# Recommender tower on one core: the widest fold as an accumulating DMA from GpSimd

## The chip, the cores and the metric

The kernel runs on one core of a Trainium2 chip. The metric is the time of one execution on the device, in microseconds (us), lower is better. Inputs and outputs are those of the reference, all in fp32.

## The reference, cut to what matters

`E` is the embedding lookup (32 fields of width 32, for a batch of 1024). Two layers multiply every pair of field and map elementwise, contract with a filter, apply relu; their maps are summed over the width and go with 16 dense values through a small network.

```python
def _cin_forward(inputs, filters):
    x0 = inputs
    prev = inputs
    outs = []
    for W in filters:                      # (1, 32*32, 128), then (1, 32*128, 128)
        z = jnp.einsum('bhd,bmd->bhmd', x0, prev)
        b, h, m, d = z.shape
        z = z.reshape(b, h * m, d)
        cur = jnp.einsum('bpd,pn->bnd', z, W[0])
        cur = jax.nn.relu(cur)
        prev = cur
        outs.append(cur)
    result = jnp.concatenate(outs, axis=1)
    return jnp.sum(result, axis=-1)
...
h = jnp.concatenate([z, dense_ctx], axis=1)
h = jnp.maximum(h @ W_top1 + b_top1, 0.0)
h = jnp.maximum(h @ W_top2 + b_top2, 0.0)
y = h @ W_top3
```

## The kernel before, in words

The work is 64 groups (`GROUPS`): 8 batch tiles of 128 rows, each with 8 groups of 4 of the 32 columns of the width. One such column of one batch tile is a tile, `j` from 0 to 3; tiles 0 and 1 are the first duo of a group, 2 and 3 the second, so there are 128 duos, and a group has 8 steps, 4 for each duo.

For the second layer TensorE makes, for each tile, the products of its 128 maps with the filters of 4 fields at a time (`fill`, three fp32r matmuls of 512 columns into one PSUM bank `inner`). A bank holds 4 blocks of 128 columns, one for each field, and each block has to be scaled by that field's value (one number per partition) and summed over all 32 fields. For each tile the first 16 fields go to ScalarE, which writes each scaled block into a place of its own in `scaled` (L498; 16 blocks of 128 columns, 2048 elements per partition and tile); the other 16 go to VectorE, which scales a block and adds it into the first of these places (L670, the chain: 32 steps for a duo). Then GpSimd folds the 16 blocks of both tiles of a duo: `fold_duo` adds the upper half to the lower, 1024 columns per tile onto 1024, then 512, then 256 (L373), and the last 128 onto 128 goes to `total` (L379). VectorE applies relu to `total` and adds it up one group later (`pool_total`, L641 and L645, and `pool_group`, L653).

`scaled` has room for two duos only. Before ScalarE's first fill of a duo it waits for the semaphore `folded`, which must show that the duo two before has been folded:

```python
if i == 0 and positive(G * DUOS + (duo - 1)):
    act.wait_ge(folded, (G * DUOS + (duo - 1)) * FOLDS)
```

TensorE in turn waits for ScalarE (`fill_scaled`, two banks) and VectorE (`chain_added`, four banks) before it overwrites a bank. Between the fills of group G stand, on every engine, the steps that prepare group G + 1: the field values are written to DRAM and read back in repeated layouts by SyncE (`spread_group`, L322 to L334: two stores of 64 KB, then `repeated` and five pieces of `pairs`, 256 KB each), VectorE makes the pairs (L614, L618), TensorE contracts them (L746), ScalarE and VectorE take the maps (L453, L623, L632).

GpSimd works its queue strictly in order. At the start it issues 48 of the 256 gathers (an indirect DMA of 128 rows of 128 bytes, L359). Then for each of the 128 duos: wait for ScalarE's fills and VectorE's chain, four folds, two gathers (as long as there are any: for the first 104 duos), and once in 8 groups `fold_pooled` (L386, L389). Every order here is that of the program text; nothing is reordered by a scheduler. After the last group the network on top runs on TensorE (L852, L857, L864); before the second half of it TensorE transposes the sums of the last batch tiles (`turn_half(1)`, L757), which needs the last fold and VectorE's `pool_group` behind it.

Of the kernel before, what the change touches and what calls it, by code (L numbers as in the profile page):

```python
# [26 lines left out]
BATCH, FIELDS, WIDTH, MAPS = 1024, 32, 32, 128  # L27
# [4 lines left out]
GROUPS_OF_BT = WIDTH // TILES  # L32
# [14 lines left out]
DUOS = TILES // 2  # L47
S_FILLS = V_FILLS = FILLS // 2
# [1 line left out]
S_RING, V_RING = 2, 4  # L50
RING = S_RING + V_RING
V_ADDS = V_FILLS * UNIT_H * 2
FOLDS = 4

PAIRS_AFTER, CONTRACT_AFTER = [0, 2], [4, 4, 5, 5, 6]
REPEAT_AFTER = [0, 2]
# [16 lines left out]

def pairs_made(G, t):

# [13 lines left out]
def dlrm_tower(nc, dense, ids, tables, w_top1, b_top1, w_top2, b_top2, w_top3, filter0, filter1, out):  # L89
    fp32, fp32r, int32 = mybir.dt.float32, mybir.dt.float32r, mybir.dt.int32  # L90
    ALU, ACT, AX = mybir.AluOpType, mybir.ActivationFunctionType, mybir.AxisListType

    with ExitStack() as ctx:
# [6 lines left out]
        def sem(name):  # L100
            return ctx.enter_context(nc.semaphore(name))
# [35 lines left out]
        scaled = sb("scaled", [P, 2, 2, S_FILLS * COLS])  # L137
        total = sb("total", [P, 2, COLS])
# [71 lines left out]
        chain_added = sem("chain_added")  # L210
        fill_scaled = sem("fill_scaled")
        folded = sem("folded")
        pooled_folded = sem("pooled_folded")
        total_added = sem("total_added")
        pooled1_added = sem("pooled1_added")
# [129 lines left out]
        @block.gpsimd  # L345
        def _(pool):
            nc.gpsimd.memset(identity[:, :], 1.0).then_inc(identity_blank, 1)
            pool.wait_ge(identity_blank, 1)
            nc.gpsimd.affine_select(out=identity[:, :], in_=identity[:, :], compare_op=ALU.is_equal,
                                    fill=0.0, base=0, pattern=[[-1, P]],  # L350
                                    channel_multiplier=1).then_inc(identity_ready, 1)

            def gather(bt, f):
                if bt == 1 and f == 0:
                    pool.wait_ge(ids_loaded, 16)
                if bt and f == 0:

                    pool.wait_ge(rows_gathered, bt * (16 * FIELDS))
                pool.indirect_dma_start(embedded[:, f, bt * WIDTH:(bt + 1) * WIDTH], None, tables[f][:, :],  # L359
                                        bass.IndirectOffsetOnAxis(ap=ids_all[:, bt, f:f + 1], axis=0)  # L360
                                        ).then_inc(rows_gathered, 16)

            def fold_duo(bt, g, duo):

                G = bt * GROUPS_OF_BT + g
                before = (G * DUOS + duo) * FOLDS
                tiles = scaled[:, duo, :, :]
                pool.wait_ge(fill_scaled, (G * DUOS + duo + 1) * (2 * S_FILLS))
                pool.wait_ge(chain_added, (G * DUOS + duo + 1) * V_ADDS)
                for n, width in enumerate((1024, 512, 256)):  # L370
                    if n:
                        pool.wait_ge(folded, before + n)
                    nc.gpsimd.tensor_tensor(tiles[:, :, 0:width], tiles[:, :, 0:width], tiles[:, :, width:2 * width],  # L373
                                            ALU.add).then_inc(folded, 1)
                pool.wait_ge(folded, before + 3)
                if positive(G - 1):
                    pool.wait_ge(total_added, (G - 1) * TILES)
                here = total[:, g % 2, duo * 2 * MAPS:(duo + 1) * 2 * MAPS].rearrange("p (j n) -> p j n", j=2)
                nc.gpsimd.tensor_tensor(here, tiles[:, :, 0:MAPS], tiles[:, :, MAPS:2 * MAPS],  # L379
                                        ALU.add).then_inc(folded, 1)  # L380

            def fold_pooled(bt):

                wide = pooled0_wide[:, bt * COLS:(bt + 1) * COLS]
                pool.wait_ge(pooled0_added, (bt + 1) * GROUPS_OF_BT + 1)
                nc.gpsimd.tensor_tensor(wide[:, 0:HALF], wide[:, 0:HALF], wide[:, HALF:COLS],  # L386
                                        ALU.add).then_inc(pooled_folded, 1)
                pool.wait_ge(pooled_folded, 2 * bt + 1)
                nc.gpsimd.tensor_tensor(pooled0[:, bt * P:(bt + 1) * P], wide[:, 0:P], wide[:, P:2 * P],  # L389
                                        ALU.add).then_inc(pooled_folded, 1)  # L390

            pool.wait_ge(first_ids_loaded, 16)
            rows = [(bt, f) for bt in range(BATCH_TILES) for f in range(FIELDS)]
            for n, (bt, f) in enumerate(rows[:FIELDS + AHEAD]):
                gather(bt, f)
                if n == DENSE_WANTED:
                    nc.gpsimd.memset(early_t[0:1, 0:1], 0.0).then_inc(dense_wanted, 1)
            for n in range(GROUPS * DUOS):
                fold_duo(n // (GROUPS_OF_BT * DUOS), n // DUOS % GROUPS_OF_BT, n % DUOS)
                first = FIELDS + AHEAD + n * GATHERS  # L400
                for bt, f in rows[first:first + GATHERS]:
                    gather(bt, f)
                bt, left = n // (GROUPS_OF_BT * DUOS), -(n + 1) % (GROUPS_OF_BT * DUOS)
                if left == 1:
                    fold_pooled(bt)
# [511 lines left out]
```

## Time and profile before

| | |
|---|---|
| median of 3 runs | 1769.7 us (1769.18 to 1769.96) |
| the profiled execution, its own time | 1770.05 us |
| its span in the profile | 1768.3 us |
| busy: TensorE, VectorE, ScalarE, GpSimd | 1717.1, 1493.7, 1297.6, 1431.4 us |
| granted TensorE clock | 1.00 over the span (2.4 GHz) |
| moved by DMA | 115.79 MB, mean 65 GB/s |

The span is the time from the first to the last recorded instruction; the execution's own time is 1.75 us longer. A group of the steady part takes some 26 us. Matmuls overlap in the rows (a matmul row of 0.39 us starts every 0.23 us), so that TensorE's busy time is the union of them. In a timeline a row with xN is N instructions of one line merged: start, length of the whole, and in brackets the idle time of the engine before it with what ended it. The issuing of a DMA is not counted as busy time of SyncE or ScalarE, but a gather's work on GpSimd has a row.

### The profile page before, as it was taken

To read this page: it belongs to the slowest core of one execution; us is meant where nothing else is said; L and a number is where in the kernel's file an instruction comes from. 1 tells how busy PE (TensorE), PEld (TensorE's weight loads), DVE (VectorE), ACT (ScalarE), POOL (GpSimd) and SP (SyncE) were. 2 spreads that over 40 slices of the span, in tenths; PEclk is the share of its full clock that TensorE was granted. 3 is DMA by queue.
4 is the path that set the end of the run, shared out by engine and by line. 5 is a ranking of instruction groups with operands and counts; after the bars stand their busy time and mean duration, and the time that the engine had idled before them with its cause. 6 is when DMAs were issued, how large, how long until landed. Compare 5 with 4: busy or idle time off the path is not lost.

```text
span 1768.3 us, 34526 instructions
## 1 busy us (share of the span) xinstructions
PE 1717.1 (97%) x6911; PEld 1286.7 (73%) x6911; DVE 1493.7 (84%) x4779; ACT 1297.6 (73%) x4579; POOL 1431.4 (81%) x791
## 2 busy tenths in 40 slices
PE   0899999999999999999999999999999999999999
PEld 0577777777777777777777777777777777777774
DVE  2688898898888888889888888888888988888883
ACT  2477787777777778778777777777877777777774
POOL 7488888888888888888888888888888886776764
PEclk9999999999999999999999999999999999999999
DMA  4212211221221221222122122122122212212200
GB/s 101 84 47 76 79 59 62 79 73 48 80 80 44 77 79 49 72 79 65 56 80 77 44 80 79 44 77 79 52 68 80 65 55 77 77 40 76 77 1 0
DMA packets 87282, 115.79 MB, mean 65 GB/s; under 512 B 15752, under 2 KB 37576, under 8 KB 87257
## 3 DMA queue, kind: packets, MB, share of 16 engines
q1 hardware_dynamic: 78777, 110.80, 19.7%
q0 software_dynamic: 8192, 4.21, 1.4%
q10 hardware_dynamic: 288, 0.52, 0.1%
q14 instruction: 19, 0.16, 0.0%
q8 instruction: 6, 0.10, 0.0%
HBM read 107.22 MB, written 8.26 MB: 65 GB/s over the span
## 4 chain that ended last, share of the span: by engine, by line
PE 97%; SPq 2%; DMA 0%; DVE 0%; issue 0%; ACT 0%
PE inner L801 27%; PE inner L803 27%; PE inner L802 27%; PE maps_sum L746 12%; SPq L241 1%; PE maps_sum L741 1%; PE inner L864 1%; PE inner L783 1%; PE inner L857 0%; PE inner L852 0%; PE maps_sum L730 0%; SPq L246 0%; DMA dense_in<-in_dense_ctx 0%; SPq L255 0%; PE inner L793 0%
## 5 line engine op out<-in xcount | busy, mean ns | idle before, releaser
L498 ACT ACTIVATE scaled<-inner,fields 128x128 f32<-128x128 f32 x4096 | 1113.9, 383 | 350.1 <-PE inner L803 326.5
L670 DVE SCALAR_TENSOR_TENSOR scaled<-inner,fields,scaled 128x128 f32<-128x128 f32 x4096 | 1131.5, 342 | 195.4 <-PE inner L803 144.2
L373 POOL TENSOR_TENSOR scaled<-scaled 128x2048 f32<-128x2048 f32 (+2 forms) x384 | 1081.6, 2817 | 233.0 <-DVE scaled L670 207.1
L801 PE MATMUL inner<-filter_high,maps_low 128*128 128x512 f32 x2048 | 864.6, 422 | 1.4 <-DVE maps_low L623 1.4
L803 PE MATMUL inner<-filter_high,maps_high 128*128 128x512 f32 x2048 | 808.4, 395 | 0.0
L802 PE MATMUL inner<-filter_low,maps_high 128*128 128x512 f32 x2048 | 807.1, 394 | 0.0
L801 PEld LDWEIGHTS inner<-filter_high,maps_low 128*128 128x128 f32 x2048 | 385.7, 188 | 126.7 <-issue 25.5
L802 PEld LDWEIGHTS inner<-filter_low,maps_high 128*128 128x128 f32 x2048 | 386.4, 189 | 109.4 <-issue 30.1
L803 PEld LDWEIGHTS inner<-filter_high,maps_high 128*128 128x128 f32 x2048 | 385.4, 188 | 90.5
L359 POOL DMA_INDIRECT embedded<-in_tbl,ids_all x256 | 244.6, 956 | 69.7 <-issue 48.5
L746 PE MATMUL maps_sum<-pairs,filter_sum 128*128 128x512 f32 x512 | 240.4, 592 | 0.0
L614 DVE TENSOR_TENSOR pairs<-pairs,spread 128x1280 f32<-128x1280 f32 x126 | 186.6, 1481 | 0.2 <-issue 0.2
L746 PEld LDWEIGHTS maps_sum<-pairs,filter_sum 128*128 128x128 f32 x512 | 96.7, 189 | 73.2 <-issue 61.4
L379 POOL TENSOR_TENSOR total<-scaled 128x256 f32<-128x256 f32 x128 | 94.8, 740 | 10.0
L470 ACT ACTIVATE last_high<-pairs,last_mask 128x512 fp32r<-128x512 f32 x64 | 46.4, 725 | 37.8 <-DVE pairs L614 35.0
L462 ACT ACTIVATE spread<-repeated 128x256 f32<-128x256 f32 x126 | 55.3, 439 | 0.0
L645 DVE SCALAR_TENSOR_TENSOR spread<-total,spread 128x128 f32<-128x128 f32 x192 | 54.3, 283 | 0.1
L453 ACT ACTIVATE maps_high<-maps_sum 128x512 fp32r<-128x512 f32 x64 | 38.3, 598 | 10.6 <-PE maps_sum L741 3.6
L774 PE MATMUL maps_sum<-identity,dense_in 128*128 128x128 f32 x4 | 1.1, 427 | 45.0 <-DMA dense_in<-in_dense_ctx 45.0
L623 DVE SCALAR_TENSOR_TENSOR maps_low<-maps_sum,maps_high 128x512 fp32r<-128x512 f32 x64 | 43.5, 680 | 1.2 <-ACT maps_high L453 1.2
L618 DVE TENSOR_TENSOR last_pairs<-pairs,last_high 128x512 fp32r<-128x512 f32 x64 | 43.4, 678 | 0.8 <-ACT last_high L470 0.8
L632 DVE SCALAR_TENSOR_TENSOR pooled_wide<-maps_sum,pooled_wide 128x512 f32 (+1 forms) x64 | 43.5, 679 | 0.0
(75 smaller groups left out, 309.2 us busy)
## 6 DMA issues: line engine op xcount, KB each, us to landing
pairs<-wrapped_fields SPq DMA_DIRECT2D x313, 256.0 KB, 4.4
repeated<-wrapped_fields SPq DMA_DIRECT2D x63, 256.0 KB, 2.9
wrapped_fields<-early_t SPq DMA_DIRECT2D x126, 64.0 KB
embedded<-in_tbl,ids_all POOLq DMA_INDIRECT x256
top<-in_W_top SPq DMA_DIRECT2D x2, 256.0 KB, 2.9
top<-in_W_top SPq DMA_DIRECT2D x1, 512.0 KB, 4.5
pairs<-wrapped_fields ACTq DMA_DIRECT2D x2, 256.0 KB, 4.9
ids_all<-in_ids SPq DMA_DIRECT2D x1, 112.0 KB, 2.3
```

Source lines behind the costliest of these rows:

```text
L359: pool.indirect_dma_start(embedded[:, f, bt * WIDTH:(bt + 1) * WIDTH], None, tables[f][:, :], bass.IndirectOffsetOnAxis(ap=ids_all[:, bt, ...
L373: nc.gpsimd.tensor_tensor(tiles[:, :, 0:width], tiles[:, :, 0:width], tiles[:, :, width:2 * width], ALU.add).then_inc(folded, 1)
L379: nc.gpsimd.tensor_tensor(here, tiles[:, :, 0:MAPS], tiles[:, :, MAPS:2 * MAPS], ALU.add).then_inc(folded, 1)
L462: nc.scalar.activation(repeated_half, repeated[:, par, half * HALF:(half + 1) * HALF], ACT.Copy).then_inc(repeated_copied, 1)
L498: last = nc.scalar.activation(scaled[:, duo, a, at:at + MAPS], s_banks[a][:, c * MAPS:(c + 1) * MAPS], ACT.Copy, scale=fields[:, par, j, i ...
L614: nc.vector.tensor_tensor(blocks, blocks, again, ALU.mult).then_inc(pairs_ready, 1)
L645: nc.vector.scalar_tensor_tensor(out=group_sum, in0=tile, scalar=0.0, in1=group_sum, op0=ALU.max, op1=ALU.add).then_inc(total_added, 1)
L670: nc.vector.scalar_tensor_tensor(out=acc, in0=v_banks[step % 2 * 2 + a][:, c * MAPS:(c + 1) * MAPS], scalar=fields[:, par, duo * 2 + a, h: ...
L746: nc.tensor.matmul(maps_sum[:, :], filter0_sum[:, t, :], pairs[:, par, t, :], start=(t == 0), stop=False).then_inc(block_contracted, 1)
L801: nc.tensor.matmul(y[:, :], low, filter1_high[:, cols], start=True, stop=False)
L802: nc.tensor.matmul(y[:, :], high, filter1_low[:, cols], start=False, stop=False)
L803: nc.tensor.matmul(y[:, :], high, filter1_high[:, cols], start=False, stop=True).then_inc(inner_ready, 1)
```

## The change

The first of the four folds of a duo, 1024 columns onto 1024 for both tiles, is no longer a `tensor_tensor` of GpSimd. `halve_duo` makes the same waits as `fold_duo` did and then issues a DMA from GpSimd's queue that reads the upper half of both tiles, adds it to the lower half (`accum_op=ALU.add`) in place, and increments the new semaphore `halved` by 16 when all has landed. The two gathers follow behind the issue, and only then `fold_duo`, which waits for `halved` and does the three folds that are left. `FOLDS` goes from 4 to 3, and with it the counts for which ScalarE and VectorE wait. Nothing is changed on another engine.

```diff
-FOLDS = 4
+
+FOLDS = 3
...
+        halved = sem("halved")
...
-            def fold_duo(bt, g, duo):
-
-                G = bt * GROUPS_OF_BT + g
-                before = (G * DUOS + duo) * FOLDS
+            def halve_duo(n):
+
+                tiles = scaled[:, n % DUOS, :, :]
+                pool.wait_ge(fill_scaled, (n + 1) * (2 * S_FILLS))
+                pool.wait_ge(chain_added, (n + 1) * V_ADDS)
+                pool.dma_start(tiles[:, :, 0:1024], tiles[:, :, 1024:2048], accum_op=ALU.add).then_inc(halved, 16)
+
+            def fold_duo(n):
+
+                G, duo = n // DUOS, n % DUOS
                 tiles = scaled[:, duo, :, :]
-                pool.wait_ge(fill_scaled, (G * DUOS + duo + 1) * (2 * S_FILLS))
-                pool.wait_ge(chain_added, (G * DUOS + duo + 1) * V_ADDS)
-                for n, width in enumerate((1024, 512, 256)):
-                    if n:
-                        pool.wait_ge(folded, before + n)
+                pool.wait_ge(halved, (n + 1) * 16)
+                for k, width in enumerate((512, 256)):
+                    if k:
+                        pool.wait_ge(folded, n * FOLDS + k)
                     nc.gpsimd.tensor_tensor(tiles[:, :, 0:width], tiles[:, :, 0:width], tiles[:, :, width:2 * width],
                                             ALU.add).then_inc(folded, 1)
-                pool.wait_ge(folded, before + 3)
+                pool.wait_ge(folded, n * FOLDS + 2)
                 if positive(G - 1):
                     pool.wait_ge(total_added, (G - 1) * TILES)
-                here = total[:, g % 2, duo * 2 * MAPS:(duo + 1) * 2 * MAPS].rearrange("p (j n) -> p j n", j=2)
+                here = total[:, G % 2, duo * 2 * MAPS:(duo + 1) * 2 * MAPS].rearrange("p (j n) -> p j n", j=2)
...
             for n in range(GROUPS * DUOS):
-                fold_duo(n // (GROUPS_OF_BT * DUOS), n // DUOS % GROUPS_OF_BT, n % DUOS)
+                halve_duo(n)
                 first = FIELDS + AHEAD + n * GATHERS
                 for bt, f in rows[first:first + GATHERS]:
                     gather(bt, f)
+                fold_duo(n)
```

GpSimd, duos 8 and 9 (counted from 0), with the gathers at which the table of the next batch tile begins. Before:

```order
L373 TENSOR_TENSOR scaled<-scaled 128x2x1024 [waits chain_added,fill_scaled]
L373 TENSOR_TENSOR scaled<-scaled 128x2x512 [waits folded]
L373 TENSOR_TENSOR scaled<-scaled 128x2x256 [waits folded]
L379 TENSOR_TENSOR total<-scaled 128x256 [waits total_added,folded]
L359 DMA embedded<-in_tbl,ids_all 128x32 [waits rows_gathered]
L359 DMA embedded<-in_tbl,ids_all 128x32
L373 TENSOR_TENSOR scaled<-scaled 128x2x1024 [waits chain_added,fill_scaled]
```

The same place of the change:

```order
L370 DMA scaled<-scaled 128x2x1024 [waits chain_added,fill_scaled]
L361 DMA embedded<-in_tbl,ids_all 128x32 [waits rows_gathered]
L361 DMA embedded<-in_tbl,ids_all 128x32
L380 TENSOR_TENSOR scaled<-scaled 128x2x512 [waits halved]
L380 TENSOR_TENSOR scaled<-scaled 128x2x256 [waits folded]
L386 TENSOR_TENSOR total<-scaled 128x256 [waits total_added,folded]
L370 DMA scaled<-scaled 128x2x1024 [waits chain_added,fill_scaled]
```

The fold of 1024 columns has become a DMA at the same place and with the same waits, the gathers stand ahead of the folds that are left, and these wait for `halved`.

GpSimd, the last two duos, where no gathers are left. Before:

```order
L379 TENSOR_TENSOR total<-scaled 128x256 [waits total_added,folded]
L386 TENSOR_TENSOR pooled_wide<-pooled_wide 128x256 [waits pooled0_added]
L389 TENSOR_TENSOR pooled<-pooled_wide 128x128 [waits pooled_folded]
L373 TENSOR_TENSOR scaled<-scaled 128x2x1024 [waits chain_added,fill_scaled]
L373 TENSOR_TENSOR scaled<-scaled 128x2x512 [waits folded]
L373 TENSOR_TENSOR scaled<-scaled 128x2x256 [waits folded]
L379 TENSOR_TENSOR total<-scaled 128x256 [waits total_added,folded]
```

The same place of the change:

```order
L386 TENSOR_TENSOR total<-scaled 128x256 [waits total_added,folded]
L393 TENSOR_TENSOR pooled_wide<-pooled_wide 128x256 [waits pooled0_added]
L396 TENSOR_TENSOR pooled<-pooled_wide 128x128 [waits pooled_folded]
L370 DMA scaled<-scaled 128x2x1024 [waits chain_added,fill_scaled]
L380 TENSOR_TENSOR scaled<-scaled 128x2x512 [waits halved]
L380 TENSOR_TENSOR scaled<-scaled 128x2x256 [waits folded]
L386 TENSOR_TENSOR total<-scaled 128x256 [waits total_added,folded]
```

Here the fold waits directly behind the DMA's issue; nothing stands between.

## Rows read from the trace of the kernel before

**Rows 1.** The page, part 1: engine, busy us, share of the span, instructions
```profile
PE 1717.1 (97%) x6911; PEld 1286.7 (73%) x6911; DVE 1493.7 (84%) x4779; ACT 1297.6 (73%) x4579; POOL 1431.4 (81%) x791
```

**Rows 2.** The page, part 4, the chain that ended last, by engine
```profile
PE 97%; SPq 2%; DMA 0%; DVE 0%; issue 0%; ACT 0%
```

**Rows 3.** Table of waits: who waited for whom, us in total, times, longest
```profile
PE maps_sum L774 <- DMA dense_in<-in_dense_ctx: 45.0, 1, 45.0
...
PEld inner L801 <- ACT scaled L498: 14.8, 62, 0.2
```

**Rows 4.** Timeline of VectorE, 1449 to 1480 us: start, length, instructions
```profile
1450.77 1.90 DVE L670 SCALAR_TENSOR_TENSOR scaled<-inner,fields,scaled 128x128 f32<-128x128 f32 x7 [0.26 <-PE inner L803]
...
1462.76 2.15 DVE L670 SCALAR_TENSOR_TENSOR scaled<-inner,fields,scaled 128x128 f32<-128x128 f32 x8
```

**Rows 5.** Timeline of GpSimd, 1449 to 1480 us
```profile
1452.82 8.48 POOL L373 TENSOR_TENSOR scaled<-scaled 128x2048 f32<-128x2048 f32 x3 [4.27 <-DVE scaled L670]
1461.38 0.74 POOL L379 TENSOR_TENSOR total<-scaled 128x256 f32<-128x256 f32 x1
1465.06 8.75 POOL L373 TENSOR_TENSOR scaled<-scaled 128x2048 f32<-128x2048 f32 x3 [2.93 <-DVE scaled L670]
1473.88 0.74 POOL L379 TENSOR_TENSOR total<-scaled 128x256 f32<-128x256 f32 x1
```

**Rows 6.** Timeline of ScalarE, 1449 to 1480 us
```profile
1451.38 2.18 ACT L498 ACTIVATE scaled<-inner,fields 128x128 f32<-128x128 f32 x8 [0.61 <-PE inner L803]
...
1463.50 2.16 ACT L498 ACTIVATE scaled<-inner,fields 128x128 f32<-128x128 f32 x8
1467.15 2.18 ACT L498 ACTIVATE scaled<-inner,fields 128x128 f32<-128x128 f32 x8 [1.49 <-PE inner L803]
...
1477.47 2.18 ACT L498 ACTIVATE scaled<-inner,fields 128x128 f32<-128x128 f32 x8 [0.61 <-PE inner L803]
```

**Rows 7.** Groups of GpSimd by line and shape: busy us, mean ns, idle before
```profile
L373 POOL TENSOR_TENSOR scaled<-scaled 128x2048 f32<-128x2048 f32 x128 | 608.7, 4755 | 212.9 <-DVE scaled L670 207.1 <-ACT scaled L498 5.8
...
L359 POOL DMA_INDIRECT embedded<-in_tbl,ids_all x256 | 244.6, 956 | 69.7 <-issue 48.5 <-DMA embedded<-in_tbl,ids_all 3.4 <-DVE scaled L670 3.2
...
L379 POOL TENSOR_TENSOR total<-scaled 128x256 f32<-128x256 f32 x128 | 94.8, 740 | 10.0
```

**Rows 8.** Line 670 on VectorE: duration ns min/median/max, first and last start
```profile
L670 DVE SCALAR_TENSOR_TENSOR scaled<-inner,fields,scaled x4096: 331/341/353, 70.7 to 1735.9; 128x128 f32<-128x128 f32 x196
```

**Rows 9.** DMA view: queues (packets, MB, share of 16 engines), issues (KB, us to landing)
```profile
q1 hardware_dynamic: 78777, 110.80, 19.7%
q0 software_dynamic: 8192, 4.21, 1.4%
...
pairs<-wrapped_fields SPq DMA_DIRECT2D x313, 256.0 KB, 4.4
repeated<-wrapped_fields SPq DMA_DIRECT2D x63, 256.0 KB, 2.9
```

**Rows 10.** Timeline of SyncE's DMA issues, 1448 to 1480 us
```profile
1464.92 0.61 SPq L334 DMA_DIRECT2D pairs<-wrapped_fields  x1
```

**Rows 11.** Timeline of all engines at the end, 1730 to 1750 us
```profile
1734.31 1.90 DVE L670 SCALAR_TENSOR_TENSOR scaled<-inner,fields,scaled 128x128 f32<-128x128 f32 x7 [0.25 <-PE inner L803]
...
1744.74 0.72 POOL L379 TENSOR_TENSOR total<-scaled 128x256 f32<-128x256 f32 x1
...
1746.89 0.29 DVE L653 TENSOR_TENSOR filter_full<-spread,filter_full 128x128 f32<-128x128 f32 x1
...
1747.41 0.14 PEld L757 LDWEIGHTS spread<-identity,filter_full 128*128 128x128 f32 x1 [0.24 <-DVE filter_full L653]
```

## The prediction

> **What bounds the kernel now.** I read the busy shares first, then the chain that ended last, then the table of waits, then the timelines of one group. TensorE is busy for 97% of the span and GpSimd for 81% [rows 1], and 97% of the last chain lies on TensorE [rows 2]: the reader is to see that GpSimd, long as its work is, never ends a wait there. In the table of waits TensorE has one long stop, 45.0 us for a transfer at the start, and its weight loads stood 14.8 us in all behind ScalarE, 62 times 0.2 us [rows 3]; no row has it wait for anything that leads to a fold. So what GpSimd saves is worth nothing by itself. What can matter is the time from the end of a duo's chain on VectorE to the end of its last fold, because ScalarE may not refill the half of `scaled` before that.
>
> That latency and its slack, from one group without gathers. The two chains of VectorE end at 1450.77 + 1.90 = 1452.67 us (the second duo of a group) and at 1462.76 + 2.15 = 1464.91 us (the first duo of the next) [rows 4]. GpSimd starts 0.15 us behind each and ends its last fold at 1461.38 + 0.74 = 1462.12 us and 1473.88 + 0.74 = 1474.62 us [rows 5]: 9.45 and 9.71 us behind the chain. ScalarE starts a first duo at 1451.38 us, the second at 1463.50 us and the next group's first at 1477.47 us, so a group takes 26.09 us [rows 6].
>
> - First duo: 1474.62 to 1477.47 us leaves 2.85 us. The loop is start of ScalarE, end of VectorE's chain (1464.91 - 1451.38 = 13.53 us), folds, next start of ScalarE. VectorE runs through its first duo almost without a gap, and its chain can't begin before ScalarE's first two fills, so I take 13.53 us as rigid. Then the folds may take 26.09 - 13.53 = **12.56 us**, whatever the other engines have in reserve; beyond it each group becomes longer by the excess.
> - Second duo: 1462.12 to 1463.50 us leaves 1.38 us, and ScalarE stands 1.49 us for TensorE behind that step [rows 6], which it could give up: 9.45 + 1.38 + 1.49 = 12.3 us.
>
> **Removed.** 128 adds of 2048 elements per partition at 4.755 us, 608.7 us of GpSimd [rows 7]. No wait of TensorE hangs on them: 0 us. Their other possible cost, a slower VectorE beside them, isn't to be seen: the 4096 chain steps of VectorE lie between 331 and 353 ns, fold running or not [rows 8]. Also 0.
>
> **Added.** 128 issues on GpSimd's queue, each of a transfer that adds 1 MB (128 x 2 x 1024 values of 4 bytes) to another 1 MB in place, and a wait for its landing ahead of the remaining folds. Behind the landing stand the folds of 1024 and 512 elements, 8.75 - 4.755 = 4.0 us with a gap, then 0.08 and 0.74 us for the last [rows 5, 7]: 4.8 us. With T for issue to landing the new latency is 0.15 + T + 4.8 us, and it passes the 12.56 us once **T is over 7.6 us**.
>
> **Moved.** The two gathers of a duo (two times 0.956 us and some 0.3 us between, 2.5 us [rows 7]) now stand between the issue and the wait. Under a T above 2.5 us they cost nothing; if T were below, they would set the start of the folds, still earlier than before. At the first gather of a batch tile GpSimd also waits for the tile before, whose rows were asked for some 13 us earlier: 0. After 104 of the 128 duos no gathers are left.
>
> **T**, which the trace doesn't show. Ordinary transfers first: q1 moved 110.80 MB in 19.7% of 16 engines' span [rows 9], that is 0.197 x 1768.3 x 16 / 110.80 = 50.3 engine-us per MB, or 3.3 us for 1.05 MB over 16 engines. The load of `repeated` (256 KB) lands after 2.9 us, of which 0.8 us is moving by this rate, so 2.1 us are fixed.
> - Lower bound, an add at the price of a copy: 2.1 + 3.3 = 5.4 us.
> - Middle: the engines must fetch both operands, twice the data in: 2.1 + 6.6 = 8.7 us. Beside it run the pair loads, whose last is issued at 1464.92 us, the very end of the first duo's chain [rows 10]. What such company costs is seen on them: 4.4 us against 2.9 for a transfer of the same size [rows 9]. I take half of that 1.5 us, since about half of the loads have landed by then: **9.4 us** for the first duo, 8.7 for the second.
> - Upper bound, two reads and a write that don't overlap, and all of the company: 2.1 + 9.9 + 1.5 = 13.5 us.
>
> I take the middle, because an add in place has two operands to bring in, and in the copies of this trace reading and writing evidently run together.
>
> **Sum.** First duo: 0.15 + 9.4 + 4.8 = 14.35 us, 1.79 us over the limit, in 63 groups (each but the last is followed by another): 113 us. The second duo's 0.15 + 8.7 + 4.8 = 13.65 us is 1.35 us over its own 12.3; this is the same delay seen from the other buffer and not added. GpSimd's own order gives nearly the same: both latencies one after the other are 28.0 us per group, against 26.09 + 1.79 = 27.88. Tail: the last chain ended at 1736.21 us, the last fold at 1745.46 us, 9.25 us, VectorE followed until 1747.18 us, and TensorE's transpose took its weights at 1747.41 us with nothing lost but an ordinary gap [rows 11]. 13.65 us in its place are 4.4 us more, of which 0.2 are hidden: 4 us. Start: the first fold stands behind the pipeline's filling, 0. Against the profiled execution's 1770.05 us that makes 1770.05 + 113 + 4 = 1887 us; the median of the runs shown, 1769.7, is 0.35 us lower, which changes nothing at this size. **1887 us**, 6.6% slower.
>
> **A rule against my T.** The pair loads and the whole of q1 show only copies [rows 9], and of them my doubling is made. The Trainium skill, "DMA: Bandwidth & Descriptors", section "Anatomy of one DMA — SWDGE (gpsimd) path", gives a transfer issued by GpSimd 2.0 us and 436 KB per us, and "Collectives: The Full Stack", section "The bandwidth ceiling: the fold count and why AG ≠ RS ≠ AR", has a reduce read two operands at half the copy's 31 GB/s per engine. By these an estimate for 64 KB per engine is 2.0 + 4.2 = 6.2 us. That would stay under the 7.6 us and cost no group anything; no row here shows it.
>
> **Rivals.**
> - *The transfer is hidden (no change).* Place: the wait for the landing. Price: none as long as T stays under 7.6 us in the first duo. For it: the DMA engines are busy with q1 for 19.7% of the span only [rows 9], and the fastest price by rows is 5.4 us. Against it: the pair loads are under way just then. With T = 5.4 us the tail's latency is 10.35 us, 1.1 us more and 0.2 hidden, so 1771 us; with 7 us, 1772.5. The page's estimate above is this case. Chance 0.2.
> - *The add is much dearer than two reads.* The upper bound, 13.5 us: 18.45 us of latency, 5.9 us over in 63 groups, and 8 us in the tail: 1770 + 371 + 8 = 2149 us; the issue itself may also hold GpSimd longer than the 0.956 us of a gather. For it: GpSimd's queue q0 moved 4.21 MB in 1.4%, 94 engine-us per MB, nearly twice as dear as q1 [rows 9], though in rows of 128 bytes. Against it: contiguous rows of 4 KB here. Chance 0.2 for T over 12 us.
> - *Faster.* TensorE's weight loads lose 14.8 us to ScalarE; if a quieter GpSimd let ScalarE finish sooner, up to that much would come back, 1755 us. Against it: the two share no wait. It needs T under 7.6 us as well. Chance 0.03.
> - *The change doesn't do what it says.* The order of GpSimd's instructions shows 128 such issues, each ahead of its gathers; what isn't sure is only how one issue is cut up. It is inside the second rival.
>
> **How the numbers follow.** Forecast, T between 7.7 and 12 us: 0.57, from 1779 us (T of 7.7: 6 us in the groups and 3 in the tail) to 12 us, where 4.4 us in 63 groups and 7 us of tail make 2054. No change 0.2, much dearer 0.2, faster 0.03. A measurement of this kernel tells 0.2% (3.5 us) from no change. The range reaches from 1768 us to 2100 us, which leaves out about 0.03 below and some 0.13 above; the forecast's own range is 1779 to 2054. Faster 0.03, same 0.2, slower 0.77.
>
> **What would show it.** Right: GpSimd's busy time falls by about 600 us and yet waits of GpSimd for its own transfer appear, some 6 us each after the gathers; ScalarE's first fill of a duo has idle time ended by GpSimd's last fold; TensorE waits for ScalarE or VectorE once per group, and a group takes 27.9 us; the landing is near 9 us, longer in the first duo than in the second. My limit of 12.56 us is wrong if groups lengthen with a latency below it, or don't above it. T is wrong if the landing row says so: under 7.6 us the first rival holds, above 12 the second. If groups lengthen while no fill waits for a fold, the cause is another, for instance pair loads that land late beside the new transfers.

## The result, and the profile after

The change takes 1935.07 us (median of 4 runs, 1931.98 to 1939.54) against 1769.83 us (4 runs), a ratio of 1.0936 with a 95% interval of 1.0915 to 1.0958: 165 us slower. The forecast was 1887 us, range 1768 to 2100. The profiled execution took 1939.54 us, its span is 1937.8 us.

The page of the change: busy times, the chain that ended last by engine and by line, and two groups of GpSimd. They answer to [rows 1, 2, 7].

```profile
PE 1782.1 (92%) x6911; PEld 1295.5 (67%) x6911; DVE 1496.3 (77%) x4779; ACT 1293.9 (67%) x4579; POOL 1001.8 (52%) x791
...
DMA 37%; POOL 22%; PE 20%; issue 10%; DVE 6%; ACT 5%; ACTq 1%; DVEq 0%; POOLq 0%
...
L380 POOL TENSOR_TENSOR scaled<-scaled 128x1024 f32<-128x1024 f32 (+1 forms) x256 | 473.3, 1849 | 672.8 <-DMA scaled<-scaled 662.7
...
L370 POOL DMA_DIRECT2D scaled<-scaled x128 | 166.6, 1301 | 140.4 <-DVE scaled L678 90.8
```

GpSimd is relieved of 430 us, and TensorE's share of the last chain falls from 97% to 20%: the transfer (37%) and GpSimd's folds behind it (22%) are now what the end hangs on. 128 transfers are issued, as the change says, and an issue holds GpSimd for 1.3 us, 166.6 us in all. That is the main reason why GpSimd's busy time fell by 430 us and not by the 600 us or so that the prediction gave as a sign: it had counted no time for the issues.

The table of waits of the change (who waited for whom, us in total, times, longest), which answers to [rows 3]:

```profile
POOL scaled L380 <- DMA scaled<-scaled: 662.7, 127, 9.4
...
PEld inner L809 <- ACT scaled L506: 163.8, 146, 2.9
...
ACT scaled L506 <- POOL total L386: 159.7, 74, 3.9
```

The second row was 14.8 us before; the third did not exist. The handing over can be followed in one group, here on GpSimd, ScalarE and VectorE, with what answers to [rows 4 to 6]. Timeline of GpSimd:

```profile
1616.94 1.19 POOL L370 DMA_DIRECT2D scaled<-scaled  x1
1624.80 3.77 POOL L380 TENSOR_TENSOR scaled<-scaled 128x1024 f32<-128x1024 f32 x2 [6.67 <-DMA scaled<-scaled]
1628.65 0.75 POOL L386 TENSOR_TENSOR total<-scaled 128x256 f32<-128x256 f32 x1
1631.43 1.20 POOL L370 DMA_DIRECT2D scaled<-scaled  x1 [2.04 <-DVE scaled L678]
1640.74 3.78 POOL L380 TENSOR_TENSOR scaled<-scaled 128x1024 f32<-128x1024 f32 x2 [8.11 <-DMA scaled<-scaled]
1644.60 0.74 POOL L386 TENSOR_TENSOR total<-scaled 128x256 f32<-128x256 f32 x1
```

Timeline of ScalarE, the starts of two first duos, and of VectorE, the end of the chain between them:

```profile
1617.33 2.17 ACT L506 ACTIVATE scaled<-inner,fields 128x128 f32<-128x128 f32 x8 [2.97 <-PE inner L811]
...
1645.64 2.17 ACT L506 ACTIVATE scaled<-inner,fields 128x128 f32<-128x128 f32 x8 [3.08 <-POOL total L386]
```

```profile
1628.73 2.15 DVE L678 SCALAR_TENSOR_TENSOR scaled<-inner,fields,scaled 128x128 f32<-128x128 f32 x8
```

The loop of the prediction closes in this group: 13.55 us from ScalarE's start to the end of the chain (1617.33 to 1630.88; 13.53 before), 0.55 to the issue, 9.31 to the start of the folds, 4.60 of folds, 0.30 to ScalarE: 28.31 us, exactly the distance of the two starts. The second duo's transfer is shorter, 1616.94 to 1624.80 us, 7.86 us. Over all groups the medians from issue to the start of the folds are 9.2 us in the first duo and 8.0 us in the second, and from the end of the chain to the last fold 14.4 and 13.3 us.

Landing of the transfer, from its own line (min/median/max), and the queue of the transfers, which answer to [rows 9]:

```profile
DMA to landing us min/median/max: 7.8/8.0/10.5
```

```profile
q0 software_dynamic: 43008, 138.44, 38.1%
```

Not all groups are of 28.3 us. Between the 62 copies of `early` in the loop (one in a group) lie 1748.7 us, 28.67 us per group against 26.09 before; 43 of the 61 single periods lie between 27.6 and 28.7 us, the other 18 between 29.1 and 30.6 us. What such a group has is seen in its windows (us, then busy us with instructions of TensorE, its weight loads, VectorE, ScalarE and GpSimd, the granted TensorE clock, DMA share, GB/s):

```profile
845.00:848.00 3.00, 2.61 (x12) 1.76 (x10) 2.44 (x8) 0.00 (x0) 2.84 (x4) 1.00 0.00 0
848.00:851.00 3.00, 1.62 (x6) 1.01 (x7) 0.57 (x3) 2.88 (x12) 2.40 (x3) 0.97 0.49 87
851.00:854.00 3.00, 3.00 (x9) 2.22 (x8) 3.00 (x9) 1.85 (x8) 0.74 (x1) 0.50 1.10 197
854.00:857.00 3.00, 3.00 (x14) 2.47 (x13) 2.52 (x10) 1.90 (x8) 1.20 (x1) 0.96 0.41 77
```

TensorE stood 1.70 us for ScalarE until 849.31 us, then its granted clock fell to 0.50, the 1.2 GHz level, and came back; in the middle of it 9 matmuls pass in 3 us, not 14. Nothing of the kind is in the trace before, where the clock is 1.00 throughout.

The end, which answers to [rows 11]: GpSimd's last fold stops at 1913.60 us, TensorE stood 5.36 us. The chain had ended at 1898.22 us, but GpSimd was busy with the duo before and with `fold_pooled` until 1901.15 us, so the latency there is 15.4 us against 9.25.

```profile
1896.32 1.90 DVE L678 SCALAR_TENSOR_TENSOR scaled<-inner,fields,scaled 128x128 f32<-128x128 f32 x7 [0.26 <-PE inner L811]
...
1901.17 1.20 POOL L370 DMA_DIRECT2D scaled<-scaled  x1
...
1912.88 0.72 POOL L386 TENSOR_TENSOR total<-scaled 128x256 f32<-128x256 f32 x1
...
1915.38 1.12 PE L765 MATMUL spread<-identity,filter_full 128*128 128x128 f32 x4 [5.36 <-DVE filter_full L661]
```

### The profile page after: what moved, and what is told of

It reads as the page before. It is cut to its first block, busy times and chain, and to the rows that moved or that the text cites. A ratio compares the mean times of both kernels' runs of the same rounds, so it can differ in the third digit from the quotient of the medians.

```text
span 1937.8 us, 34526 instructions
## 1 busy us (share of the span) xinstructions
PE 1782.1 (92%) x6911; PEld 1295.5 (67%) x6911; DVE 1496.3 (77%) x4779; ACT 1293.9 (67%) x4579; POOL 1001.8 (52%) x791
## 3 DMA queue, kind: packets, MB, share of 16 engines
q0 software_dynamic: 43008, 138.44, 38.1%
## 4 chain that ended last, share of the span: by engine, by line
DMA 37%; POOL 22%; PE 20%; issue 10%; DVE 6%; ACT 5%; ACTq 1%; DVEq 0%; POOLq 0%
DMA scaled<-scaled 37%; POOL scaled L380 16%; PE inner L809 6%; DVE scaled L678 6%; PE inner L811 6%; PE inner L810 5%; ACT scaled L506 5%; POOL total L386 3%; POOL embedded L361 2%; PE maps_sum L754 1%; PE inner L872 1%; DVE pairs L622 0%; DMA embedded<-in_tbl,ids_all 0%; DVEq L675 0%; POOL pooled_wide L393 0%
## 5 line engine op out<-in xcount | busy, mean ns | idle before, releaser
L809 PE MATMUL inner<-filter_high,maps_low 128*128 128x512 f32 x2048 | 887.9, 434 | 100.6 <-ACT scaled L506 94.2
L380 POOL TENSOR_TENSOR scaled<-scaled 128x1024 f32<-128x1024 f32 (+1 forms) x256 | 473.3, 1849 | 672.8 <-DMA scaled<-scaled 662.7
L811 PE MATMUL inner<-filter_high,maps_high 128*128 128x512 f32 x2048 | 819.0, 400 | 0.0
L810 PE MATMUL inner<-filter_low,maps_high 128*128 128x512 f32 x2048 | 817.3, 399 | 0.0
L809 PEld LDWEIGHTS inner<-filter_high,maps_low 128*128 128x128 f32 x2048 | 391.3, 191 | 284.1 <-ACT scaled L506 163.8
L810 PEld LDWEIGHTS inner<-filter_low,maps_high 128*128 128x128 f32 x2048 | 392.9, 192 | 103.6 <-issue 28.4
L811 PEld LDWEIGHTS inner<-filter_high,maps_high 128*128 128x128 f32 x2048 | 391.5, 191 | 92.8
L361 POOL DMA_INDIRECT embedded<-in_tbl,ids_all x256 | 259.6, 1014 | 87.3 <-issue 83.6
L370 POOL DMA_DIRECT2D scaled<-scaled x128 | 166.6, 1301 | 140.4 <-DVE scaled L678 90.8
```

The costliest lines, as they stand in the source:

```text
L370: pool.dma_start(tiles[:, :, 0:1024], tiles[:, :, 1024:2048], accum_op=ALU.add).then_inc(halved, 16)
L809: nc.tensor.matmul(y[:, :], low, filter1_high[:, cols], start=True, stop=False)
L810: nc.tensor.matmul(y[:, :], high, filter1_low[:, cols], start=False, stop=False)
L811: nc.tensor.matmul(y[:, :], high, filter1_high[:, cols], start=False, stop=True).then_inc(inner_ready, 1)
```

## The experiments

Eleven kernels ran beside the change; each ratio is to the kernel before, timed beside it on the same chip (its medians: 1769.71, 1769.74 and 1769.85 us).

| kernel | us | ratio, 95% interval | mean group, us | clock |
|---|---|---|---|---|
| the change | 1935.07 | 1.0936 (1.0915 to 1.0958) | 28.67 | 0.983 |
| e_delay | 2030.26 | 1.1461 (1.143 to 1.1491) | 30.17 | 0.963 |
| e_ahead | 1808.47 | 1.0219 (1.0202 to 1.0236) | 26.66 | 0.996 |
| e_traffic | 1777.79 | 1.0044 (1.0027 to 1.0061) | 26.22 | 0.999 |
| e_plain | 1781.66 | 1.0065 (1.0048 to 1.0082) | 26.29 | 1.0 |
| e_behind | 2045.36 | 1.1552 (1.1533 to 1.1571) | 30.45 | 0.972 |
| e_half | 1775.12 | 1.0027 (1.0016 to 1.0039) | 26.17 | 1.0 |
| e_company | 1880.98 | 1.0627 (1.0609 to 1.0644) | 27.77 | 0.997 |
| e_first | 1795.39 | 1.0144 (1.0128 to 1.0159) | 26.51 | 0.996 |
| e_second | 1797.01 | 1.0154 (1.0138 to 1.0169) | 26.55 | 0.999 |
| e_busy | 1910.98 | 1.08 (1.0785 to 1.0815) | 28.23 | 0.998 |
| e_early | 1823.96 | 1.0296 (1.028 to 1.0312) | 26.97 | 0.994 |

The mean group is the time between the first and the last of the loop's 62 copies of `early`, by 61.

**The transfer's traffic, without its latency.**

```diff
-                pool.dma_start(tiles[:, :, 0:1024], tiles[:, :, 1024:2048], accum_op=ALU.add).then_inc(halved, 16)
+                if n:
+                    pool.wait_ge(halved, n * 16)
+                pool.dma_start(spare[:, :, :], filter1_low[:, 0:2048].rearrange("p (a c) -> p a c", a=2).bitcast(fp32),
+                               accum_op=ALU.add).then_inc(halved, 16)
...
-                pool.wait_ge(halved, (n + 1) * 16)
```

> The change's DMA without its latency: the same 1 MB accumulating transfer is issued at the same place, but from filter1_low into a spare buffer, and the folds don't wait for it. Left out: the upper 1024 columns of a tile's blocks are not added. Latency of the first duo: 1.6 us of issue, 2.7 us of gathers and 4.5 us of folds, 9 us. Theory: no group gets longer, 1768 to 1774 us, though the DMA engines are as busy as in the change. Rival (traffic): the pair loads land later and groups lengthen, 1850 us or more.

Measured 1777.79 us. The DMA engines are as busy as in the change (q0 38.3%), and 58 of the 61 periods are of 26.1 us, so the traffic lengthens no ordinary group; three of 27.2 to 30.4 us early in the run make 7.4 of the 8 us, by which the time lies above what was expected. In these a gather starts late, one after 8.06 us and one (at 370.24 us) after 5.14 us, where the program has GpSimd wait for nothing:

```profile
301.78 0.98 POOL L362 DMA_INDIRECT embedded<-in_tbl,ids_all  x1 [8.06 <-issue]
```

The gather shown, the 82nd, is late in the change too, by 6.94 us; why is open. So 157 of the 165 us need the wait.

**The latency, without the traffic.** The kernel before, with the gathers and an idle add ahead of the folds (`low_halves` is a view of filter1_low, `nn` the number of the duo):

```diff
                 pool.wait_ge(chain_added, (G * DUOS + duo + 1) * V_ADDS)
+                first = FIELDS + AHEAD + nn * GATHERS
+                for bt_, f_ in rows[first:first + GATHERS]:
+                    gather(bt_, f_)
+                w = 512 if rows[first:] else 1024
+                if nn:
+                    pool.wait_ge(idled, nn)
+                nc.gpsimd.tensor_tensor(spare[:, :, 0:w], low_halves[:, :, 0:w], low_halves[:, :, 1024:1024 + w],
+                                        ALU.add).then_inc(idled, 1)
```

> The kernel before (all four folds on GpSimd, no accumulating DMA) with 4.8 us put ahead of a duo's folds: the two gathers (2.5 us) and an idle add of 2.4 us into a spare buffer, and where no gathers are left an idle add of 4.8 us. The first duo's latency from the end of the chain to the last fold becomes 9.7 + 4.9 = 14.6 us, what the change has, without any of its DMA traffic. Theory (the latency alone sets the time): groups of 13.55 + 14.6 + 0.3 = 28.5 us, TensorE's granted clock dips as in the change, and 1920 to 1945 us in all. Rival (the added DMA traffic slows loads or engines): about 1770 us, since there is none.

Measured 2030.26 us, with no added DMA. Latency alone makes a loss of this kind, but a larger one than the expected 1920 to 1945 us: the expectation looked at the first duo only. Here the second duo's latency is 14.95 us (in the change 13.3), and it is the one for which ScalarE waits. GpSimd and ScalarE, one group:

```profile
906.55 0.96 POOL L361 DMA_INDIRECT embedded<-in_tbl,ids_all  x1 [2.56 <-DVE scaled L679]
...
920.01 0.72 POOL L391 TENSOR_TENSOR total<-scaled 128x256 f32<-128x256 f32 x1
```

```profile
920.84 3.34 ACT L507 ACTIVATE scaled<-inner,fields 128x128 f32<-128x128 f32 x12 [4.02 <-POOL total L391]
```

The latency is not all of it. From ScalarE's start of a second duo to the end of its chain it takes 15.63 us here (890.15 to 905.78 us), where it takes 14.1 us in e_ahead below. In between TensorE had stood 2.48 us until 891.34 us and then ran at the 1.2 GHz level for a while:

```profile
892.00:895.00 3.00, 2.93 (x8) 2.15 (x7) 2.16 (x8) 2.40 (x10) 2.98 (x3) 0.54 0.05 6
```

15.63 + 14.95 + 0.11 = 30.69 us is the period of this group (ScalarE's starts at 890.15 and 920.84 us); about 1.5 us of it are the clock's.

**Just under the limit.** The same with the gathers alone ahead of the folds (and, after the last gathers, the idle add of 512 columns).

```diff
-                w = 512 if rows[first:] else 1024
-                if nn:
-                    pool.wait_ge(idled, nn)
-                nc.gpsimd.tensor_tensor(spare[:, :, 0:w], low_halves[:, :, 0:w], low_halves[:, :, 1024:1024 + w],
-                                        ALU.add).then_inc(idled, 1)
+                if not rows[first:]:
+                    w, done = 512, nn - (len(rows) - FIELDS - AHEAD) // GATHERS
+                    if done:
+                        pool.wait_ge(idled, done)
+                    nc.gpsimd.tensor_tensor(spare[:, :, 0:w], low_halves[:, :, 0:w], low_halves[:, :, 1024:1024 + w],
+                                            ALU.add).then_inc(idled, 1)
```

> The kernel before with only the two gathers put ahead of a duo's folds (and, where no gathers are left, an idle add of 2.4 us): latency 9.7 + 2.5 = 12.2 us, just under the 26.09 - 13.53 = 12.56 us of the prediction, less the 0.3 us from the last fold to ScalarE's next fill. Theory of a threshold: within 0.3% of before (1769 to 1775 us, of which up to 2.5 us in the tail). Rival (every added us of latency costs a part of itself, or GpSimd's order binds earlier): 1800 us or more.

Measured 1808.47 us, so the expectation missed. As long as there are gathers a group takes 26.55 us, afterwards 26.1. Again ScalarE waits at the second duo:

```profile
909.39 0.73 POOL L392 TENSOR_TENSOR total<-scaled 128x256 f32<-128x256 f32 x1
```

```profile
910.24 4.37 ACT L508 ACTIVATE scaled<-inner,fields 128x128 f32<-128x128 f32 x16 [1.50 <-POOL total L392]
```

```profile
922.46 1.90 DVE L680 SCALAR_TENSOR_TENSOR scaled<-inner,fields,scaled 128x128 f32<-128x128 f32 x7 [0.26 <-PE inner L813]
```

The rows give the reason, a step of my prediction: I let the second duo's folds have 12.3 us, since ScalarE could give up 1.49 us of waiting. But ScalarE's start at 910.24 us is followed by its last fills at 920.28 us and the end of the chain at 924.36 us: from ScalarE's start to the end of the chain it still takes 14.1 us, only 1.1 us less than before (15.26), because TensorE sets the pace there: after its last wait for ScalarE (0.50 us, until 912.46 us) it has no idle row until the chain's end. So this limit is 26.09 - 14.13 - 0.12 (from the fold to ScalarE) = 11.8 us. The gathers make the latency 12.3 us, the idle add 11.9 us. The longer groups make some 23 of the 39 us; three groups of 28.2 to 31.2 us make 12 more, in the first of which the 114th gather starts 5.25 us late (at 512.50 us).

**Which duo.** The kernel before, with the gathers ahead of the folds in one of the two duos (here the second; e_first has `duo == 0` and the other half of the gathers).

```diff
+                if duo == 1:
+                    first = FIELDS + AHEAD + nn * GATHERS
+                    for bt_, f_ in rows[first:first + GATHERS]:
+                        gather(bt_, f_)
...
-                for bt, f in rows[first:first + GATHERS]:
+                for bt, f in rows[first:first + GATHERS] if n % DUOS != 1 else []:
```

> The kernel before with the gathers ahead of the folds in the first duo of a group only. e_ahead and the trace of e_company showed the second duo's loop as the one that binds early. Theory: the first duo bears its 12.3 us of latency (13.55 + 12.3 + 0.3 = 26.1 us), so 1769 to 1773 us. Rival (it was the first duo that cost e_ahead its 39 us): 1795 us or more.

> The kernel before with the gathers ahead of the folds in the second duo only. Theory: its loop is 14.13 us from ScalarE's start to the end of the chain (not less: TensorE, not ScalarE, sets it), plus 12.3 us of latency and 0.12 us to ScalarE, 26.55 us, 0.46 us over in the 52 groups with gathers: 1790 to 1800 us. Rival: 1769 to 1773 us.

e_second: 1797.01 us, groups of 26.55 us while there are gathers, as expected. e_first: 1795.39 us, which by its time is the rival. Its periods, however, are 26.1 us but for eleven of 27 to 30.6 (and one of 26.4), and six of these, of 28.6 to 29.1 us, stand exactly 8 groups apart, where the gather of a new batch tile also waits for the rows of the tile before. In this kernel these had been asked for just ahead, behind the second duo's folds. GpSimd at such a place:

```profile
615.12 0.94 POOL L359 DMA_INDIRECT embedded<-in_tbl,ids_all  x1 [0.30 <-issue]
620.00 0.94 POOL L359 DMA_INDIRECT embedded<-in_tbl,ids_all  x1 [3.94 <-ACT scaled L502]
```

The first duo bears 12.3 us in the ordinary groups; the cost is of another wait, which I had not counted. GpSimd stands 3.8 to 4.4 us ahead of that gather in all six. That it is this wait is read from its place, not tried. The longest period, 30.56 us, has the 114th gather 4.74 us late, as e_ahead has; the rest stay unexplained.

**An add against a copy.**

```diff
-                pool.dma_start(tiles[:, :, 0:1024], tiles[:, :, 1024:2048], accum_op=ALU.add).then_inc(halved, 16)
+                pool.dma_start(spare[:, :, :], tiles[:, :, 1024:2048]).then_inc(halved, 16)
```

> The change with a plain copy of the same 1 MB into a spare buffer in place of the accumulation, waited for in the same way. Left out: the upper 1024 columns are not added. Theory (an add in place costs two reads, 332 ns per row of 4 KB against 166): landing after 8.0 - 2.6 = 5.3 us in the second duo and 6 to 6.7 us in the first, latency under 12 us, so no longer group: 1770 to 1774 us. Rival (a transfer issued by GpSimd is slow in itself): landing near 8 us and 1930 us as in the change.

Landing and queue of the copy:

```profile
spare<-scaled POOLq DMA_DIRECT2D x128, 1024.0 KB, 4.9
...
q0 software_dynamic: 43008, 138.44, 20.2%
```

It lands after 4.9 us instead of 8.0 in the median, and q0 takes 0.202 x 1779.8 x 16 / 138.44 = 41.6 engine-us per MB, in the change 0.381 x 1937.8 x 16 / 138.44 = 85.3, a factor of 2.05. That is the doubling of the prediction. The time, 1781.66 us, is 12 us over before, 0.2 us per group by the means, and above the 1770 to 1774 us expected. The first duo's copy, beside the pair loads, keeps the folds waiting for 7.2 us in the median, not 6 to 6.7, which makes a latency of 12.3 us, just at what the first duo's loop bears (26.09 - 13.55 - 0.30 = 12.24 us); in some groups it is more.

**Half by DMA, half by GpSimd.**

```diff
-                pool.dma_start(tiles[:, :, 0:1024], tiles[:, :, 1024:2048], accum_op=ALU.add).then_inc(halved, 16)
+                pool.dma_start(tiles[:, :, 0:512], tiles[:, :, 1024:1536], accum_op=ALU.add).then_inc(halved, 16)
+                nc.gpsimd.tensor_tensor(tiles[:, :, 512:1024], tiles[:, :, 512:1024], tiles[:, :, 1536:2048],
+                                        ALU.add).then_inc(quartered, 1)
```

> Half of the fold by DMA: the transfer adds 512 of the 1024 columns of each tile (512 KB), and GpSimd adds the other 512 (2.4 us) ahead of its gathers. Theory: landing after 8.0 - 2.65 = 5.4 us alone and 6.5 us beside the pair loads, GpSimd's own work ahead of the wait 1.3 + 0.3 + 2.4 + 2.7 = 6.7 us, so a latency of 6.9 + 4.6 = 11.5 us: under 12.26, no longer group, 1770 to 1774 us. Rival (an accumulating DMA hurts at any size): 1800 us or more.

Landing after 5.2 us, 1775.12 us, 5 us over before and 1 us over what was expected: an accumulating DMA costs little while it is short enough, and brings nothing either.

**Without company.**

```diff
+                cols = COLS if isinstance(G, int) else 64
...
-                    sp.dma_start(pairs[:, par, t, :], rows_of_pair(par, DIST * t, 1, DIST)).then_inc(moved_loaded[par][t], 16)
+                    sp.dma_start(pairs[:, par, t, 0:cols], rows_of_pair(par, DIST * t, 1, DIST, cols)).then_inc(moved_loaded[par][t], 16)
```

> The change with pair loads of an eighth of their bytes in all groups from the second on (64 of 512 columns; the rest of pairs is stale, so the first layer is wrong). Theory: the accumulating DMA of the first duo loses its company and lands after 7.9 us like that of the second: latency 0.15 + 7.9 + 4.75 = 12.8 us, groups of 13.55 + 12.8 + 0.3 = 26.65 us, 0.56 us over 26.09 in 63 groups, with shorter stalls of TensorE no or few dips of its clock: 1805 to 1825 us. Rival (the pair loads don't matter to the transfer): 1925 us or more.

1880.98 us, not 1805 to 1825: the company costs 54 us, with the dips of the clock that go with it (0.997 against 0.983), but the rest is more than expected. The first duo's transfer does land after 8 us. Then the second duo's loop binds:

```profile
900.52 1.32 POOL L371 DMA_DIRECT2D scaled<-scaled  x1 [2.22 <-DVE scaled L679]
...
912.41 1.05 POOL L387 TENSOR_TENSOR total<-scaled 128x256 f32<-128x256 f32 x1
```

```profile
913.58 4.37 ACT L507 ACTIVATE scaled<-inner,fields 128x128 f32<-128x128 f32 x16 [2.60 <-POOL total L387]
```

The chain of that second duo had ended at 899.95 us (13.5 us of latency), the next one ends at 925.81 + 1.90 = 927.71 us, 14.13 us behind ScalarE's start. 14.13 + 13.5 + 0.12 = 27.75 us, the period of 46 of its 61 groups, within 0.15 us.

**The gathers back behind the folds.**

```diff
                 halve_duo(n)
+                fold_duo(n)
                 first = FIELDS + AHEAD + n * GATHERS
                 for bt, f in rows[first:first + GATHERS]:
                     gather(bt, f)
-                fold_duo(n)
```

> The change with the two gathers behind the folds, as before, not behind the issue. Theory: in the 104 duos with gathers GpSimd's own order now binds, since nothing runs under the transfer: per group both latencies and four gathers, 14.5 + 12.9 + 5.3 = 32.7 us against 28.7, in 52 groups, 4.0 x 52 = 208 us more than the change: about 2140 us. Rival (only the buffer loop counts, gathers sit beside it): within 1% of the change, 1925 to 1950 us.

2045.36 us, 110 us over the change: the order of GpSimd binds, as expected, but the expectation (208 us) was nearly twice too high. It had put both latencies and all gathers end to end with the company in; but nothing is lost here between a chain's end and an issue, as the chain has long ended when GpSimd comes to it, and a transfer takes 8.1 us in the median of both duos, not 9.3 in the first. In GpSimd's rows nothing is left between the end of the gathers (914.26 us) and the next issue:

```profile
898.76 1.38 POOL L370 DMA_DIRECT2D scaled<-scaled  x1
906.87 3.78 POOL L380 TENSOR_TENSOR scaled<-scaled 128x1024 f32<-128x1024 f32 x2 [6.73 <-DMA scaled<-scaled]
...
913.27 0.99 POOL L361 DMA_INDIRECT embedded<-in_tbl,ids_all  x1 [0.30 <-issue]
914.22 1.41 POOL L370 DMA_DIRECT2D scaled<-scaled  x1
```

**TensorE's stops filled.**

```diff
+                    if more2 and step == 1:
+                        pe.wait_ge(pooled0_added, G + 2)
+                        for _ in range(5):
+                            nc.tensor.matmul(maps_sum[:, :], filter1_high[:, 0:P], filter1_high[:, 0:COLS], start=True,
+                                             stop=True)
```

> The change, and in the second step of each group (where TensorE stands about 1.6 us for ScalarE) five idle matmuls of 512 columns, 1.2 us, into the bank of maps_sum, whose content is dead there. Theory: the groups of 30 us of the change come from dips of the granted clock to 0.5 that follow TensorE's stops; with the stops filled the dips go, all groups take 27.9 to 28.3 us, and the time is 1885 to 1905 us. Rival (the dips don't come from the stops, or don't cost): 1930 us or more, since the matmuls bring nothing.

1910.98 us: 24 us less than the change by doing 310 matmuls more. The windows of the change and of this kernel over the same 400 us (columns as above):

```profile
500.00:900.00 400.00, 378.32 (x1481) 277.82 (x1480) 320.55 (x1034) 277.13 (x991) 220.51 (x172) 0.98 0.59 135
```

```profile
500.00:900.00 400.00, 397.45 (x1586) 292.07 (x1585) 327.30 (x1056) 284.75 (x1014) 224.37 (x175) 1.00 0.60 137
```

The clock stays at 1.00 and hardly a group is over 29 us. The gain is less than the theory had asked for (30 to 50 us), so part of the loss had other causes; two groups between 98 and 158 us take near 30 us even here.

**The transfer issued earlier.**

```diff
-                pool.wait_ge(chain_added, (n + 1) * V_ADDS)
-                pool.dma_start(tiles[:, :, 0:1024], tiles[:, :, 1024:2048], accum_op=ALU.add).then_inc(halved, 16)
+                pool.dma_start(tiles[:, :, MAPS:1024], tiles[:, :, 1024 + MAPS:2048], accum_op=ALU.add).then_inc(halved, 16)
...
+                pool.wait_ge(chain_added, (n + 1) * V_ADDS)
+                nc.gpsimd.tensor_tensor(tiles[:, :, 0:MAPS], tiles[:, :, 0:MAPS], tiles[:, :, 1024:1024 + MAPS],
+                                        ALU.add).then_inc(quartered, 1)
```

> The change with the transfer issued as soon as ScalarE's fills of the duo are done, 2.9 us (first duo) and 1.9 us (second) ahead of the end of VectorE's chain; it leaves out the block into which VectorE adds (128 of 1024 columns), which GpSimd adds itself after the chain (0.5 us). Theory: counted from the end of the chain the transfer of the first duo lands after 0.55 + 8.4 - 2.9 = 6.1 us, of the second after 5.7 us, the latencies are 10.7 and 10.3 us, both under their limits: 1770 to 1780 us. Rival (the cost is of the DMA's load, not of its latency): 1900 us or more.

1823.96 us: two thirds of the loss are gone, not all, as 1770 to 1780 us would have meant. The wait of ScalarE for the fold falls from 159.7 to 71.7 us. But the transfer of the first duo now runs with all of the pair loads, not with half:

```profile
904.82 1.31 POOL L370 DMA_DIRECT2D scaled<-scaled  x1
...
912.18 3.79 POOL L384 TENSOR_TENSOR scaled<-scaled 128x1024 f32<-128x1024 f32 x2 [2.62 <-DMA scaled<-scaled]
...
916.71 1.33 POOL L370 DMA_DIRECT2D scaled<-scaled  x1
...
927.22 3.78 POOL L384 TENSOR_TENSOR scaled<-scaled 128x1024 f32<-128x1024 f32 x2 [5.75 <-DMA scaled<-scaled]
```

7.36 and 10.51 us with two times 4.6 us of folds are 27.1 us in GpSimd's order without a gap (the issues at 904.82 and 916.71 us follow straight on a fold), more than 26.09. What was won at the end of the chain was lost to contention and to GpSimd's own order.

## Why the forecast held where it did, and where it failed, point by point

- **TensorE bounds, and GpSimd's relief is worth nothing**: held. e_traffic, e_plain and e_half all relieve GpSimd and none is faster.
- **The loss goes through the latency from chain to last fold, not through traffic**: shown from both sides, by e_traffic (traffic without wait, 8 us) and by e_delay (wait without traffic, 260 us).
- **The limit of the first duo, 12.56 us**: 13.55 us of the loop stayed rigid in the change. Two hand-overs were missing in it: 0.55 us, not 0.15, from the chain to an issue, and 0.30 us from the last fold to ScalarE. Together 0.85 us, against 0.15 counted, so that the transfer may take 26.09 - 13.55 - 0.55 - 0.30 - 4.60 = 7.1 us, not 7.6.
- **The limit of the second duo, 12.3 us**: failed. It is 11.8 us, since I took all of ScalarE's idle time for slack and TensorE's pace let only 1.1 us of it go (e_ahead, e_second, e_company). In the change itself the first duo's loop is the longer one, so the error didn't reach the time; without the pair loads it would have (27.77 us per group, not 26.65).
- **T**: taken 9.4 and 8.7 us, measured 9.31 and 7.86 us in the group shown, 9.2 and 8.0 in the median. The whole latency of the first duo, 14.35 us forecast and 14.4 measured, is nearer than its terms, by luck: transfer and folds were taken some 0.4 us too long and the hand-over to the issue 0.4 us too short. The doubling is shown by e_plain, a factor of 2.05 in engine time, and the company by e_company. The estimate from the Trainium skill's "DMA: Bandwidth & Descriptors", section "Anatomy of one DMA — SWDGE (gpsimd) path", and "Collectives: The Full Stack", section "The bandwidth ceiling: the fold count and why AG ≠ RS ≠ AR", 6.2 us, is lower than the 7.86 us of the undisturbed transfer, and the measurement decides. The half rate of a reduce, which the second section of the Trainium skill states, agrees with the factor of 2.05.
- **The sum, 117 us for 165**: a term was missing, the clock. After its stops TensorE ran at the 1.2 GHz level for stretches, and e_busy puts 24 us on that. The prediction had let TensorE wait once per group and gave the wait no price beyond its length. The rest goes by the groups: 28.23 us in e_busy, against 27.88 forecast, times 63 is 22 us, the hand-overs less a few tenths on folds and transfer. The tail cost 6 us, not 4, because GpSimd came to its last issue late. 63 x (28.67 - 26.09) = 163 us and 6 us make the 169 us of the profiled execution.
- **Moved gathers cost nothing**: held, as they end 4.0 us after the start of an issue (819.35 to 823.33 us) and the landing comes at 8; behind the folds they would cost 110 us (e_behind).

## What to carry to other kernels

Taking work off an engine that doesn't bound brings nothing and can lose; what decides is the latency from its input to the buffer's release, against the slack in the loop of that buffer, worked out for each buffer with the hand-overs in it. Idle time of an engine in that loop is slack only as far as the engine it waits for can also move. And TensorE, where it bounds and begins to stop, can pay twice, for the stop and for a lower clock after it, as it did here.

## What the runs showed of the hardware

- An accumulating DMA in SBUF, 1 MB in rows of 4 KB onto 1 MB, lands 7.8 us after its issue at the least, 8.0 in the median and 10.5 us at the most; the copy of 1 MB 4.5, 4.9 and 8.3 us. The long ones stand beside the pair loads: in the second duo no fold starts more than 8.1 us behind the issue of the add, or 5.0 us behind that of the copy. The issue holds GpSimd for 1.30 us, that of the copy for 0.75 us (753 ns in the median of its line).
- An issue on GpSimd starts 0.55 to 0.77 us behind the semaphore for which it waited (chain end 1630.88 us, issue 1631.43 us; in e_first 910.30 and 911.07 us), an add 0.15 us.
- GpSimd's folds were not a burden on VectorE before; its chain steps take 342 ns in the mean with the folds gone, as with them.
- Stops of TensorE of 1.70 us (the change, until 849.31 us) and 2.48 us (e_delay, until 891.34 us) were followed by stretches near the 1.2 GHz level: a granted clock of 0.50 from 851 to 854 us, and of 0.54 from 892 to 895 us.
- Single gathers on GpSimd start 5 to 8 us late with no wait of the program before them: the 82nd in the change (6.94 us), e_traffic (8.06) and e_busy (6.63), the 114th in e_ahead (5.25). Why is open.
